# A window-attention kernel: queries and keys projected apart at 64 channels, with scores and attention on quarters of the array

### Which function is being tuned?

```python
Q = _conv1x1(xp, wq); K = _conv1x1(xp, wk); V = _conv1x1(xp, wv)   # (64, 128) weights
Qw, Kw, Vw = (to_win(Q), to_win(K), to_win(V))                      # (B*nH*nW, 49, 64)
attn = jax.nn.softmax(jnp.einsum('nqc,nkc->nqk', Qw, Kw) * scale, axis=-1)
ow = jnp.einsum('nqk,nkc->nqc', attn, Vw)
...
y = _conv1x1(ow, wo)
inv = bn_gamma / jnp.sqrt(bn_var + BN_EPS)
return y * inv[None, :, None, None] + (bn_beta - bn_mean * inv)[None, :, None, None]
...
x = x + _L0_conv_ref(_gn(x), ...)
```

### What was edited?

The folded matrix is given up: queries and keys are projected each for itself with 64x128 weights. The first 8 windows of an octet go to partitions 0 to 63 of PSUM and the other 8 to partitions 64 to 127, so that each of the 12 float16 matmuls has 64 output rows. Scores contract over 64 channels, attention over 49 tokens, and each of their matmuls sits in one quarter (64x64) of the array; the zero-padded doubled probability tile goes, and its copy is one ACT instruction in place of two. Attention writes into the banks of the projection (qk_ps), scores take two banks, and attention runs a step behind values and transposes. TensorE's order in a step becomes projection, values, scores, attention, output, transposes. The set-up transposes and scales three weight matrices in place of two.

```diff
 OUTPUT_LEAD = 4
-VALUE_LEAD = 5
+ATTEND_LEAD = 5
+VALUE_LEAD = 6
 SCORE_LEAD = 7
 PROJECT_LEAD = 8
 SPLIT_LEAD = 9
 XN_LEAD = 11
+TRAIL = PROJECT_LEAD - ATTEND_LEAD
...
-        ax_ps = ps("ax_ps", [P, 2, 512])
-        sc_ps = ps("sc_ps", [P, 512])
+
+        qk_ps = ps("qk_ps", [P, 2, 512])
+        sc_ps = ps("sc_ps", [P, 2, 512])
         pt_ps = ps("pt_ps", [P, 512])
         v_ps = ps("v_ps", [P, 512])
-        o_ps = ps("o_ps", [P, 512])
         y_ps = [ps(f"y_ps{j}", [P, 512]) for j in range(2)]
...
+        def w_ps(n):
+            return (sc_ps[:, 0, 0:MID], sc_ps[:, 1, 0:MID], v_ps[:, 0:MID])[n]
...
             def scores():
-                return sc_ps[:, 0:QCOL].rearrange("p (a t) -> p a t", t=TOK)
+                return sc_ps[:, :, :].rearrange("p h (b t) -> p (h b) t", t=P)[:, :, 0:TOK]
...
-            def copy_ax(g, n):
-                act.wait_ge(ax_done, OCTETS * g + n + 1)
+            def copy_qk(g, n):
+                act.wait_ge(qk_done, OCTETS * g + n + 1)
                 if n >= 2:
                     act.wait_ge(sc_done, OCTETS * g + n - 1)
-                nc.scalar.activation(axn[n % 2][:, :, :], ax_ps[:, :, 0:QCOL], ACT.Copy).then_inc(ax_copied, 1)
+                nc.scalar.activation(qk[n % 2][:, :, :], qk_ps[:, :, 0:QCOL], ACT.Copy).then_inc(qk_copied, 1)
...
-                for a in range(2):
-                    rows = slice(PAD * a, PAD * a + TOK)
-                    nc.scalar.activation(pt[n % 2][rows, :, a, :],
-                                         pt_ps[rows, :].rearrange("p (b t) -> p b t", t=PAD)[:, :, 0:TOK],
-                                         ACT.Copy).then_inc(pt_copied, 1)
+                nc.scalar.activation(pt[n % 2][:, :, :],
+                                     pt_ps[:, :].rearrange("p (b t) -> p b t", t=PAD)[:, :, 0:TOK],
+                                     ACT.Copy).then_inc(pt_copied, 1)
...
-                nc.scalar.activation(ot[n % 2][:, :].rearrange("p (i w j) -> p w i j", i=WIN, j=WIN),
-                                     o_ps[:, 0:QCOL].rearrange("p (w i j) -> p w i j", i=WIN, j=WIN),
+                nc.scalar.activation(ot[n % 2][:, :].rearrange("p (d a t) -> p a d t", d=HALF, a=2),
+                                     qk_ps[:, :, 0:HALF * TOK].rearrange("p a (d t) -> p a d t", t=TOK),
                                      ACT.Copy).then_inc(o_copied, 1)
...
             def step(g, k, last=False, crossing=False):
+                if there(k + PROJECT_LEAD, last):
+                    copy_qk(g, k + PROJECT_LEAD)
+                if there(k + VALUE_LEAD, last):
+                    copy_values(g, k + VALUE_LEAD)
+                if there(k + ATTEND_LEAD, last):
+                    copy_attended(g, k + ATTEND_LEAD)
+                if there(k + XN_LEAD, last):
+                    normalise(g, k + XN_LEAD, gn_next if crossing and k + XN_LEAD >= OCTETS else gn)
+                if there(k + SCORE_LEAD, last):
+                    exps(g, k + SCORE_LEAD)
                 if there(k + VALUE_LEAD, last):
                     copy_probs(g, k + VALUE_LEAD)
-                if there(k + PROJECT_LEAD, last):
-                    copy_ax(g, k + PROJECT_LEAD)
...
-            def split_product(out, stationary, moving):
-                (sh, sl), (mh, ml) = stationary, moving
-                nc.tensor.matmul(out, sh, mh, start=True, stop=False)
-                nc.tensor.matmul(out, sh, ml, start=False, stop=False)
-                return nc.tensor.matmul(out, sl, mh, start=False, stop=True)
+            def split_products(outs, stationary, moving):
+
+                products = [(s, m) for s, m in ((0, 0), (0, 1), (1, 0))]
+                for i, (s, m) in enumerate(products):
+                    for out, stat, move in zip(outs, stationary, moving):
+                        last = nc.tensor.matmul(out, stat[s], move[m], start=i == 0, stop=i == 2)
+                return last
 
             def transposes(g, n):
                 pe.wait_ge(norm_done, RING * g + n + 1)
                 if n > 0:
-                    pe.wait_ge(pt_copied, 2 * (RING * g + n))
-                for d in range(PAIRS // 2):
+                    pe.wait_ge(pt_copied, RING * g + n)
+                for d in range(HALF):
                     last = nc.tensor.transpose(pt_ps[:, d * P:(d + 1) * P],
                                                pnorm[n % 2][:, 2 * d:2 * d + 2, :].rearrange("p a t -> p (a t)"),
                                                id_sb[:, :])
@@ -678,13 +681,17 @@
             def project(g, n):
                 pe.wait_ge(xl_ready, RING * g + n + 1)
                 if n > 0:
-                    pe.wait_ge(ax_copied, RING * g + n)
+                    pe.wait_ge(qk_copied, RING * g + n)
+                if n > TRAIL:
+
+                    pe.wait_ge(o_copied, RING * g + n - TRAIL)
                 j, w = tile_of(n)
-                for q in range(2):
-                    last = split_product(ax_ps[:, q, 0:QCOL].rearrange("p (w t) -> p w t", t=TOK),
-                                         (a_hi[:, :], a_lo[:, :]),
-                                         [part[j][:, w + QW * q:w + QW * (q + 1), 0:TOK] for part in (xh, xl)])
-                last.then_inc(ax_done, 1)
+                x = [[part[j][:, w + QW * h:w + QW * (h + 1), 0:TOK] for part in (xh, xl)] for h in range(2)]
+                for r in range(2):
+                    outs = [qk_ps[MID * h:MID * (h + 1), r, 0:QCOL].rearrange("p (w t) -> p w t", t=TOK)
+                            for h in range(2)]
+                    last = split_products(outs, [(w_hi[r][:, :], w_lo[r][:, :])] * 2, x)
+                last.then_inc(qk_done, 1)
 
             def values(g, n):
                 if n > 0:
@@ -692,46 +699,53 @@
                 j, w = tile_of(n)
                 for b in range(PAIRS):
                     pair = [part[j][:, w + 2 * b:w + 2 * b + 2, :].rearrange("p w t -> p (w t)") for part in (xh, xl)]
-                    last = split_product(v_ps[:, b * MID:(b + 1) * MID], pair, (v_hi[:, :], v_lo[:, :]))
+                    last = split_products([v_ps[:, b * MID:(b + 1) * MID]], [pair], [(w_hi[2][:, :], w_lo[2][:, :])])
                 last.then_inc(v_done, 1)
...
             def scores(g, n):
-                pe.wait_ge(ax_copied, RING * g + n + 1)
+                pe.wait_ge(qk_copied, RING * g + n + 1)
                 if n > 0:
                     pe.wait_ge(sub_done, RING * g + n)
-                j, w = tile_of(n)
-                for s in range(PAIRS):
-                    for h in range(2):
-                        last = nc.tensor.matmul(sc_ps[PAD * h:PAD * h + TOK, s * TOK:(s + 1) * TOK],
-                                                xn[j][:, w + QW * h + s, :],
-                                                axn[n % 2][:, h, s * TOK:(s + 1) * TOK],
-                                                start=True, stop=True)
+                pe.nop(nofuse=True)
+                for b in range(HALF):
+                    for c in range(2):
+                        for h in range(2):
+                            e, a = b // 2, b % 2
+                            rows = slice(MID * h, MID * (h + 1))
+                            col = (4 * e + 2 * c + a) * TOK
+                            last = nc.tensor.matmul(sc_ps[PAD * c:PAD * c + TOK, h, b * P:b * P + TOK],
+                                                    qk[n % 2][rows, 0, col:col + TOK],
+                                                    qk[n % 2][rows, 1, col:col + TOK], start=True, stop=True)
                 last.then_inc(sc_done, 1)
 
-            def attend(g, n):
-                pe.wait_ge(pt_copied, 2 * (RING * g + n + 1))
+            def attend(g, n, end):
+                pe.wait_ge(pt_copied, RING * g + n + 1)
                 pe.wait_ge(v_copied, RING * g + n + 1)
-                if n > 0:
-                    pe.wait_ge(o_copied, RING * g + n)
-                for b in range(PAIRS):
-
-                    d, h = b // 2, b % 2
-                    last = nc.tensor.matmul(o_ps[PAD * h:PAD * (h + 1), 2 * d * TOK:2 * (d + 1) * TOK],
-                                            vt[n % 2][0:ROWS, PAIRS // 2 * h + d, :],
-                                            pt[n % 2][0:ROWS, b, :, :].rearrange("p a t -> p (a t)"),
-                                            start=True, stop=True)
+
+                pe.wait_ge(qk_copied, RING * g + min(n + TRAIL + 1, end))
+                pe.nop(nofuse=True)
+                for d in range(HALF):
+                    for a in range(2):
+                        for h in range(2):
+                            rows = slice(PAD * a, PAD * a + TOK)
+                            last = nc.tensor.matmul(qk_ps[PAD * h:PAD * (h + 1), a, d * TOK:(d + 1) * TOK],
+                                                    vt[n % 2][rows, HALF * h + d, :],
+                                                    pt[n % 2][rows, HALF * h + d, :], start=True, stop=True)
```

(109 more changed lines are left out.)

### Where does the old version spend its time?

How to read it: one execution, slowest core, us unless ns; L and a number is a source line. 1 busy time by engine, 2 the same in 40 slices (tenths; PEclk the granted TensorE clock), 3 DMA queues, 4 the chain that set the end, 5 groups by cost and what they waited for, 6 DMA issues and landing times.

```text
span 2648.1 us, 116950 instructions
## 1 busy us (share of the span) xinstructions
PE 2506.1 (95%) x46087; PEld 2049.7 (77%) x46087; DVE 1930.9 (73%) x4340; ACT 2267.7 (86%) x3588; POOL 1669.6 (63%) x1552
## 2 busy tenths in 40 slices
PE   0599999999999999999999999999999999999998
PEld 0488877888778887788877887878877888788887
DVE  8777777777777777777777777777777777765565
ACT  0499988999889998899988998989988999888887
POOL 2466666666566666666656666666666666666664
PEclk9999999999999999999999999999999999999999
DMA  9566656666566666666666665666666666444442
GB/s 347 215 245 251 245 228 232 246 255 254 219 247 244 248 245 230 243 246 244 248 230 235 253 255 219 255 239 247 245 231 240 248 244 246 159 165 161 162 167 98
DMA packets 110780, 611.26 MB, mean 231 GB/s; under 512 B 13088, under 2 KB 13408, under 8 KB 110688
## 3 DMA queue, kind: packets, MB, share of 16 engines
q1 hardware_dynamic: 110688, 610.42, 61.1%
HBM read 404.85 MB, written 205.52 MB: 230 GB/s over the span
## 4 chain that ended last, share of the span: by engine, by line
PE 92%; issue 5%; DVE 2%; ACT 1%; POOL 0%; SPq 0%; ACTq 0%; DMA 0%; DVEq 0%; POOLq 0%
PE y_ps L733 16%; PE sc_ps L705 16%; PE o_ps L719 15%; PE pt_ps L673 11%; PE ax_ps L664 6%; PE ax_ps L665 6%; PE ax_ps L666 6%; PE v_ps L665 4%; PE v_ps L666 4%; PE v_ps L664 4%; DVE moments L364 1%; ACT pt L598 0%; DVE stats L462 0%; DVE prob L392 0%; POOL xl L265 0%
## 5 line engine op out<-in xcount | busy, mean ns | idle before, releaser
L278 POOL TENSOR_TENSOR pnorm<-prob,rinv 128x392 f32<-128x392 f32 x512 | 432.6, 845 | 893.7 <-DVE rinv L404 893.7
L265 POOL TENSOR_TENSOR xl<-xn,xh 128x784 f16<-128x784 f32 x512 | 835.5, 1632 | 1.1 <-ACT xn L575 0.8
L385 DVE TENSOR_REDUCE smax<-sc_ps 128x8 f32<-128x392 f32 x512 | 289.7, 566 | 642.8 <-PE sc_ps L705 629.2
L415 DVE SCALAR_TENSOR_TENSOR os<-y_ps,bias,xs 128x392 f32<-128x392 f32 x1024 | 628.8, 614 | 54.2 <-PE y_ps L733 54.0
L598 ACT ACTIVATE pt<-pt_ps 49x392 f32<-49x392 f32 x1024 | 507.7, 496 | 104.0 <-PE pt_ps L673 51.1
L353 DVE BATCH_NORM_STATS2 stats<-st 128x392 f32 (+1 forms) x992 | 543.7, 558 | 5.1 <-DMA st<-x_dram 5.1
L575 ACT ACTIVATE xn<-xs,gn 128x784 f32<-128x784 f32 x435 | 482.6, 1110 | 63.7 <-issue 63.7
L705 PE MATMUL sc_ps<-axn,xn 128*49 128x49 f32 x16384 | 482.0, 211 | 12.4 <-DVE prob L392 12.4
L719 PE MATMUL o_ps<-pt,vt 113*64 113x98 f32 x8192 | 461.1, 253 | 32.3 <-issue 30.1
L733 PE MATMUL y_ps<-ot,woT 64*128 64x196 f32 x4096 | 483.7, 355 | 0.9 <-DVE os L415 0.9
L271 POOL CAST xh<-xn 128x784 f16<-128x784 f32 x512 | 438.7, 857 | 70.7 <-ACT xn L575 70.7
(11 more groups left out here) (76 smaller groups left out, 3342.6 us busy)
## 6 DMA issues: line engine op xcount, KB each, us to landing
xs<-x_dram SPq DMA_DIRECT2D x256, 784.0 KB, 5.2
out_dram<-os SPq DMA_DIRECT2D x256, 784.0 KB, 3.7
st<-x_dram SPq DMA_DIRECT2D x248, 784.0 KB, 6.7
id_sb<-ident_dram SPq DMA_DIRECT2D x1, 64.0 KB, 4.0
wo_sb<-wo_dram SPq DMA_DIRECT2D x2, 32.0 KB, 3.5
wq_sb<-wq_dram SPq DMA_DIRECT2D x1, 32.0 KB, 5.4
wk_sb<-wk_dram SPq DMA_DIRECT2D x1, 32.0 KB, 5.0
wv_sb<-wv_dram SPq DMA_DIRECT2D x1, 32.0 KB, 4.6
```

Source lines behind the costliest of these rows:

```text
L265: nc.gpsimd.tensor_tensor(xl[j][:, w, 0:TOK], xn[j][:, w, :], xh[j][:, w, 0:TOK], ALU.subtract).then_inc(xl_ready, 1)
L415: nc.vector.scalar_tensor_tensor(po, y_ps[h][:, 0:QCOL].rearrange("p (i c) -> p i c", i=WIN), bias[:, :], px, ALU.add, ALU.add).then_inc(y ...
```

### How fast was the old version?

| | |
|---|---|
| median of 3 runs | 2653.2 us (2652.55 to 2654.91) |
| profiled execution, its own time | 2649.92 us |
| its span | 2648.1 us |
| TensorE matmul (PE) busy | 2506.1 us, 95%, 46087 instructions |
| weight load (PEld) busy | 2049.7 us, 77% |
| ACT busy | 2267.7 us, 86% |
| DVE busy | 1930.9 us, 73% |
| POOL busy | 1669.6 us, 63% |
| granted TensorE clock | 0.992 of full speed |
| DMA | 611.26 MB, mean 231 GB/s |

### What did the forecast say?

TensorE was taken to bound the kernel: a step of 4.84 - 0.77 + 0.18 + 0.05 = 4.30 us gave 2653 - 512 x 0.54 = 2377 us, 2400 with some waits; 8 chances in 10 for 2210 to 2720 us.

### Faster or slower?

The kernel now needs 25.7% more time.

The changed kernel takes 3333.37 us (median of 4 runs, 3332.77 to 3338.68) against 2652.88 us before: a ratio of 1.2573 (95% interval 1.2551 to 1.2595). It is a quarter slower, where 2400 us were forecast.

A forecast was written before the change was run, and what follows sets the result against it.

The forecast's parts named there:

- TensorE bounds the kernel: Whole kernel before the change: TensorE's own work is 92% of the chain, and a step lasts 4.84 us.
- Scores on quarters of the array fall from 0.84 to 0.45 us a step: Scores stage: 32 records of 49 columns stay, and four overlapping tiles bring it to about 0.45 us.
- The way to the other side that was named: Quarters issue no faster than 0.026 us a record, projection halves overlap partly: about 2830 us; slower in general had 0.30.
- Attention falls from 0.83 to 0.45: Attention stage: 16 records of 98 columns become 32 of 49 on quarters, taking about 0.45 us a step.
- The projection, in twice the matmuls of half the height, goes from 1.02 to 1.2: Projection stage: 12 matmuls with 64 output rows; 1.02 us at full overlap, 1.15 to 1.35 at imperfect; 1.2 taken.
- The rest of the step stays: Output, values and transposes, at 0.86, 0.79 and 0.50 us a step, were said not to change.
- a further switch of tiling: TensorE's step: one more change between array tilings, allowed 0.05 us a step.
- The other engines leave room: ACT at 4.43 us a step, less about 0.5, and DVE at 3.77 allow a 4.3 us step, with little slack.
- attention's new wait for ScalarE's copy of the projection: Attention's wait on the projection's copy lies behind values and scores, and should cost at most 0.1 us.
- the time as 512 steps of the sum of stages: Whole kernel: saving 0.54 us in each of 512 steps takes 2653 us to 2377, or 2400 with some waits.

### Why was the prediction wrong?

**The main cause.** The change makes TensorE's loop body too long to stay with the engine. The loop is written out for 8 steps, and one run through it is a pass. Attention goes from 8 float32 matmuls a step to 16 (each two weight loads and two matmul records, so 32 records more) and the projection from 6 float16 matmuls to 12 (12 records more), that is 352 in the 8 steps of a pass, nearly all that lies between 1507 and 1861 records. Every pass then fetches nine packets of instructions of 16 KB (572 in all, 11 before), TensorE stands idle until they are there, and after the idle time the clock is granted at its lower level of 1.2 GHz (0.868 of full speed in the mean, 0.992 before). With nothing altered but a pass of 4 steps in place of 8, and the ring of float16 tiles that goes with it, the changed kernel took 2494.75 us with 10 packets, 6% faster than before in place of 26% slower. Of the 837.5 us between these two, 529.6 are idle time of TensorE and 307.9 are longer busy time of the same 57351 matmul records, nearly all of it the lower clock.

**"TensorE bounds the kernel": right, of before.** Its own work was 92% of the chain that ended last. After the change it is 31%, with issue (waiting for nothing that the profile shows) at 40%.

**Scores on quarters of the array fall from 0.84 to 0.45 us a step: right.** Measured 0.40, for the same 32 records of 49 columns. The way to the other side that was named, a floor of 0.026 us a record in which quarters gain nothing, did not come about: 0.40 over 32 is 0.0125 us. The slow outcome came from elsewhere.

**Attention falls from 0.83 to 0.45: right in kind, too large.** It fell to 0.60, from its first record to output's.

**The projection, in twice the matmuls of half the height, goes from 1.02 to 1.2: right.** Measured 1.15; each pair of halves of 392 columns starts 0.17 us after the last, as one full-height matmul did.

**The rest of the step stays: nearly.** Output, values and transposes took 2.30 us where they had taken 2.15. The 0.15 us more includes what was allowed as 0.05 for a further switch of tiling. The whole step was put at 4.30 us and undisturbed ones take 4.45, 8% less than 4.84.

**The other engines leave room, and attention's new wait for ScalarE's copy of the projection costs at most 0.1 us a step: right.** The wait was 11.3 us in all. It isn't far off, though: with the matmuls of the values cut to a third (2481.78 us, where 2180 had been expected) attention waited for that copy 507 times, for 158.6 us of idle time.

**The step that failed: the time as 512 steps of the sum of stages.** This takes it that TensorE always has its next instruction. The count of instructions in a pass was never made, though the change gives it away: 12 and 16 matmuls written out where there were 6 and 8. That this alone costs time was shown without the change: the kernel before, written out for 16 steps a pass, took 2838.32 us in place of 2659.05, with 443 packets. And with the changed kernel's loop kept at 8 steps, the time followed the length of the pass and not the quarters: 3333.37 us at 1861 records, 2783.82 at 1733 (a third of the values' matmuls left out), 2481.78 at 1605 (two thirds left out), where the matmuls left out are worth only some 0.27 and 0.53 us a step. In the kernel of 2783.82 us the 25 passes that fetched took 47.9 us in the mean and the 37 that didn't took 37.7. With the loop short, the forecast's sum nearly stands: 2494.75 us with a pass of 4 steps, 4% above the 2400 forecast and inside the range of 2210 to 2720 us.

What stays open is why the changed kernel loses 13.3 us a pass (837.5 over 63 passes; 8.4 idle, 4.9 in longer busy time) for nine packets, when the kernel before with 16 steps loses 6.1 us (188.3 between the spans, over 31 passes; 4.0 idle, 2.1 busy) for some fourteen. In the latter only the gap at the branch is large, 4.1 us in the mean. In the former it is 3.6 us, and there are gaps of 0.8 us and more in straight-line code too, and 151 of these 171 end 1.2 to 1.7 us after a packet of instructions has landed. So TensorE waits for these packets; but nothing was run that tells whether they are asked for too late or come too slowly, nor why they are in time in the other kernel.

### What carries over to other kernels?

Count the instructions that one pass of a written-out loop gives to an engine, and look at the packets of the instruction queue before and after: a change that halves the matmuls' time by doubling their number can lose more in fetching than it gains. Before giving up such a change, shorten the pass. In a trace the sign is idle time that ends by "issue" between two instructions with no wait between them, once per pass or more often, with a lower granted clock after it. At the branch the same idle time can be put down to a semaphore that had long been up: 123.3 us of it stood here as waits for GpSimd's xl, which had ended 3.0 us or more before.

### What did the runs show of the hardware that was not expected?

- Fetching sets in sharply: a pass of 1605 records left 12 packets in the whole run, one of 1861 left 572. At 1733, 25 passes of 62 fetched nine packets and the others none (47.9 and 37.7 us in the mean).
- The clock adds to the loss. Over 52 us of the changed kernel, about the length of a pass (windows from the span's start; length, busy time of each engine, granted clock, DMA share, GB/s):

```profile
1204.00:1222.00 18.00, 18.00 (x402) 13.47 (x398) 14.48 (x32) 14.57 (x23) 9.69 (x9) 0.94 0.37 137
1222.00:1240.00 18.00, 14.83 (x306) 10.87 (x306) 9.60 (x21) 9.93 (x17) 9.67 (x9) 0.81 0.60 221
1240.00:1256.00 16.00, 9.94 (x214) 7.21 (x210) 6.19 (x15) 6.15 (x10) 6.45 (x6) 0.72 0.56 210
```

  The first stretch is full and its 402 matmuls run at 0.94; the last is 62% full and is granted 0.72.
- Four quarters overlap well even in float32: 32 score records of 49 columns took 0.40 us on quarters and 0.84 on two column halves, and two float16 matmuls of 392 columns on the two column halves took the 0.17 us of one on the full array.
